# A graph transformer kernel: weight halves moved from GpSimd to VectorE, and counting interleaved with conditioning

**Profile.** The page is one execution under the profiler, slowest core; times in us unless marked ns, Lnnn a source line. Parts: engine busy times, 40 slices in busy tenths (PEclk is TensorE's granted clock), DMA queues, the critical chain, the costliest instruction groups (busy, mean ns, idle before and its releaser), DMA issues. The chain is left out here.

```text
span 2042.8 us, 33899 instructions
## 1 busy us (share of the span) xinstructions
PE 1931.2 (95%) x11664; PEld 1583.2 (78%) x11664; DVE 1369.0 (67%) x2790; ACT 788.6 (39%) x1525; POOL 498.7 (24%) x561
## 2 busy tenths in 40 slices
PE   5898999999999999999999999999999999999999
PEld 2455888898879889888897898888979988865543
DVE  6877558888775588887655888776578888740111
ACT  2222455555432255554223555442245554340000
POOL 1000243112362411214424212062241121510000
PEclk8999999999999999999999999999999999999999
DMA  4012453110300111202001110211031104210000
GB/s 131 25 49 50 139 155 119 35 35 25 113 17 35 60 36 35 59 25 88 31 31 50 48 57 24 80 34 42 23 83 36 35 25 126 67 49 0 1 21 30
DMA packets 50717, 108.34 MB, mean 53 GB/s; under 512 B 18143, under 2 KB 18195, under 8 KB 50608
## 3 DMA queue, kind: packets, MB, share of 16 engines
q1 hardware_dynamic: 50608, 106.87, 17.8%
HBM read 83.60 MB, written 23.25 MB: 52 GB/s over the span
## 5 line engine op out<-in xcount | busy, mean ns | idle before, releaser
L1437 PE MATMUL ps<-kT,qg 128*125 128x512 f32 (+1 forms) x1440 | 318.2, 366 | 13.8 <-DVE nmx L1128 11.4
L1437 PE MATMUL ps<-PT,V 125*128 125x250 f32 x2400 | 312.7, 284 | 1.6 <-DVE PT L1144 1.6
L1128 DVE CUSTOM_DVE_ANT_0 pbuf<-ps,bt 125x1250 f32<-125x1250 f32 x160 | 233.3, 1458 | 120.3 <-PE ps L1530 106.1
L1437 PEld LDWEIGHTS ps<-kT,qg 128*125 128x125 f32 x1440 | 249.6, 190 | 83.0 <-issue 19.0
L763 ACT ACTIVATE PT<-ps 125x500 fp32r<-125x500 f32 (+1 forms) x480 | 214.4, 520 | 238.3 <-PE ps L1530 238.2
L1437 PEld LDWEIGHTS ps<-PT,V 125*128 125x128 f32 x2400 | 289.5, 190 | 2.9 <-DVE PT L1144 2.9
L757 ACT ACTIVATE pbuf<-pbuf,nmx 125x1250 f32<-125x1250 f32 x160 | 214.9, 1343 | 170.2 <-DVE nmx L1128 170.2
L1144 DVE TENSOR_TENSOR PT<-ps,PT 125x500 fp32r<-125x500 f32 (+1 forms) x480 | 253.3, 583 | 2.0 <-ACT PT L763 1.8
L1530 PE MATMUL ps<-ident,pbuf 125*125 125x125 f32 x1600 | 203.3, 274 | 15.2 <-DVE pbuf L1137 15.2
L1530 PEld LDWEIGHTS ps<-ident,pbuf 125*125 125x125 f32 x1600 | 188.0, 189 | 18.2 <-DVE pbuf L1137 17.5
L516 POOL CAST qg<-qc 128x250 fp32r<-128x250 f32 x80 | 46.4, 580 | 471.7 <-PE ps L1437 469.3
(11 more groups left out here) (189 smaller groups left out, 2762.6 us busy)
## 6 DMA issues: line engine op xcount, KB each, us to landing
bt<-edge_bias_scratch SPq DMA_DIRECT2D x40, 546.9 KB
q_scratch<-qc SPq DMA_DIRECT2D x16, 500.0 KB, 2.6
qc<-q_scratch SPq DMA_DIRECT2D x16, 500.0 KB, 4.7
counts_scratch<-cblk SPq DMA_DIRECT2D x10, 546.9 KB
c_rows<-counts_scratch SPq DMA_DIRECT2D x10, 546.9 KB
edge_bias_scratch<-b_rows SPq DMA_DIRECT2D x10, 546.9 KB
counts<-counts_scratch SPq DMA_DIRECT2D x10, 546.9 KB
wm<-in_L_gnn_wo_dram SPq DMA_DIRECT2D x4, 1024.0 KB, 8.5
```

Of the source, the lines that this page charges most:

```text
L1128: v.tensor_tensor_reduce(out=P[:, u, :], in0=ps_S, in1=bt[:, u, :], scale=-1.0, scalar=FLOOR, op0=ALU.add, op1=ALU.min, accum_out=nmx[:, u ...
L1437: e = mm(out_, lhs(a), rhs(b), start=start and i == 0, stop=stop and i == 2)
```

**Old kernel.**

- median of 3 runs: 2042.19 us (2035.58 to 2043.1)
- profiled execution, its own time: 2044.91 us
- span of the profile: 2042.8 us
- busy PE / VectorE / ScalarE / GpSimd: 1931.2 (95%) / 1369.0 (67%) / 788.6 (39%) / 498.7 (24%) us
- granted PE clock, 40 to 60 us / 600 to 640 us: 0.64 / 0.96
- first layer's counting: about 16 to 191 us
- VectorE's lower half of a whole weight tensor, 128x2048 (L1013, L1102): 2.28 us
- PE waits for VectorE's norm (L1088 before L1459), whole span: 17.8 us in 9 waits
- PE waits for GpSimd's hT (L576), whole span: 7.6 us in 12 waits

**Computes.**

```python
def _cond_layer_norm(x, cond, sw, sb, bw, bb):
    xn = (x - mean(x)) * rsqrt(var(x) + EPS)
    return xn * (1.0 + cond @ sw + sb) + (cond @ bw + bb)

def _forward(x, edge_index, noise_levels, ...):
    freqs = arange(1, 33) * (2.0 * np.pi / 16)
    ph = noise_levels * freqs
    emb = concatenate([sin(ph), cos(ph)], axis=-1)
    cond = silu(emb @ f_w1 + f_b1) @ f_w2 + f_b2
    for i in range(4):
        y = _cond_layer_norm(x, cond, s1_w[i], s1_b[i], b1_w[i], b1_b[i])
        x = x + _sparse_attention(y, src, dst, wq[i], bq[i], wk[i], bk[i], wv[i], bv[i], wo[i], bo[i])
        y = _cond_layer_norm(x, cond, s2_w[i], s2_b[i], b2_w[i], b2_b[i])
        x = x + relu(y @ m_w1[i] + m_b1[i]) @ m_w2[i] + m_b2[i]
    return x

h = maximum(_layernorm(x), 0.0)
x = x + _forward(h, edge_index, node_vec1, ...)
h = maximum(_layernorm(x), 0.0)
return x + _gcn2(relu(_gcn1(h)))      # degrees and sums over the same edges
```

**Modification.** Five things are changed. The lower halves of the next layer's attention weights are made on VectorE (`split_next`), in four pieces of 128x512 a tensor, placed between the norm's steps of an MLP chunk, whose loop on VectorE is written out; GpSimd no longer makes them. `split_wo`, the output weights' halves on GpSimd, comes after the first two heads of the second chunk's q instead of before them. In the counting stage, the two small products of the conditioning are each made in three column pieces in a bank of their own, one piece ahead of each of tiles 1 to 6, with their evictions between ACT's evictions of counts; node statistics, norm steps and weight splits are spread over the tiles; the first layer norm is begun at tile 8. The number of trios ahead of a tile is a constant 0 for the first two tiles, and PE reads it apart from the tile's own number. At the end of the counting, the first scale and bias product comes ahead of the last transposes.

```diff
--- before.py
+++ after.py
@@ -474,14 +474,6 @@
             g.memset(lnS[:, :, :].bitcast(F32), 0.0).then_inc(s["consts"], 1)
             pool.wait_ge(s["consts"], CONSTS)
 
-            def split_wa(raw, l, n, i):
-
-                pool.wait_ge(s["wa_hi"], 3 * l + n + 1)
-                settled(pool)
-                for k in range(KD):
-                    e = g.tensor_tensor(wa[:, i, 1, k], raw[:, i, k], wa[:, i, 0, k].bitcast(F32), ALU.subtract)
-                e.then_inc(s["wa"], 1)
-
             def split_ln(i):
 
                 pool.wait_ge(s["ldLN"], 192 * (i + 1))
@@ -582,8 +574,13 @@
                 for h in range(H):
                     q_head(l, 0, h)
                 v_split(l, NC - 1)
-                split_wo(l)
-                with pool.Fori(0, NC - 1) as g_:
+                for h in range(H):
+                    pool.wait_ge(s["S"], UNITS * NC * l + 2 * h + 2)
+                    q_head(l, 1, h)
+                    if h == 1:
+                        split_wo(l)
+                attn_bias(l, 0)
+                with pool.Fori(1, NC - 1) as g_:
                     G = l * NC + g_
                     for h in range(H):
                         pool.wait_ge(s["S"], UNITS * G + 2 * h + 2)
@@ -606,10 +603,6 @@
                         mlp_bias(l, c + 1)
                     if last and c > 0:
                         add_x(c - 1)
-                    if c == 1:
-                        pool.wait_ge(s["wmS"], 2 * l + 2)
-                    if 0 < c < 4 and not (last and c > 1):
-                        split_wa(wa_raw, l + 1, c - 1, 0 if last else 3 - c)
 
             for i in range(2):
                 pool.wait_ge(s[f"cnt_out{i}"], NT * 16)
@@ -628,13 +621,19 @@
             act.wait_ge(s["emb_f"], 1)
             sc.activation(embT[:, :], phr[:, :], ACT.Sin, scale=6.2831850).then_inc(s["emb"], 1)
             act.wait_ge(s["consts"], CONSTS)
-            act.wait_ge(s["emb_h"], 3)
-            act.wait_ge(s["small_ld"], 16 * 5)
-            sc.activation(h1T[:, :], psf[0:C, ACC[1]:ACC[1] + N], ACT.Silu, bias=fb[:, 0:1]).then_inc(s["h1"], 1)
-            sc.preload_act_table_set("natural_log_exp_and_others")
-            act.wait_ge(s["cond_mm"], 3)
-            for a, b in COLS:
-                sc.activation(condT[0:C, a:b], psf[0:C, ACC[1] + a:ACC[1] + b], ACT.Identity, bias=fb[:, 1:2]).then_inc(s["condT"], 1)
+
+            def h1_out(i):
+
+                a, b = COLS[i]
+                act.wait_ge(s["emb_h"], i + 1)
+                act.wait_ge(s["small_ld"], 16 * 5)
+                sc.activation(h1T[:, a:b], ps[0:C, 7, 0:b - a], ACT.Silu, bias=fb[:, 0:1]).then_inc(s["h1"], 1)
+
+            def cond_out(i):
+
+                a, b = COLS[i]
+                act.wait_ge(s["cond_mm"], i + 1)
+                sc.activation(condT[0:C, a:b], ps[0:C, 7, 0:b - a], ACT.Identity, bias=fb[:, 1:2]).then_inc(s["condT"], 1)
 
             def count_out(t):
 
@@ -667,22 +666,18 @@
                 for i in (2, 1, 0):
                     sc.activation(wa[:, i, 0], wm[:, i], ACT.Copy).then_inc(s["wa_hi"], 1)
 
-            def node_relu():
+            def node_rsqrt():
 
                 act.wait_ge(s["i_st"], 2)
                 sc.activation(dis_a[:, :], mv_all[:, :, 1], ACT.Ln, bias=eps[:, :]).then_inc(s["i_st"], 1)
                 act.wait_ge(s["i_st"], 3)
                 sc.activation(dis0[:, :], dis_a[:, :], ACT.Exp, scale=-0.5).then_inc(s["i_st"], 1)
+
+            def node_relu():
+
                 act.wait_ge(s["i_st"], 9)
                 for t in range(NT):
                     sc.activation(z[:, t, :], z[:, t, :], ACT.Relu, bias=dis_b[:, t:t + 1], scale=dis[:, t:t + 1]).then_inc(s["z0"], 1)
-
-            count_out(0)
-            node_relu()
-            split_wa_hi()
-            for t in range(1, NT):
-                count_out(t)
-                blocks_out(t - 1)
 
             def rsqrt0(f):
 
@@ -690,6 +685,24 @@
                 sc.activation(lnv[:, :], mv[:, :, 1], ACT.Ln, bias=eps[:, :]).then_inc(s["lnv"], 1)
                 act.wait_ge(s["lnv"], f + 1)
                 sc.activation(r0[:, :], lnv[:, :], ACT.Exp, scale=-0.5).then_inc(s["r0"], 1)
+
+            count_out(0)
+            for t in range(1, NT):
+                if t <= 3:
+                    h1_out(t - 1)
+                elif t <= 6:
+                    cond_out(t - 4)
+                if t == 4:
+                    sc.preload_act_table_set("natural_log_exp_and_others")
+                    node_rsqrt()
+                if t == 6:
+                    node_relu()
+                if t == 8:
+                    rsqrt0(0)
+                count_out(t)
+                blocks_out(t - 1)
+                if t == 2:
+                    split_wa_hi()
 
             def front_relu(c):
 
@@ -861,7 +874,6 @@
                         if c < 3:
                             split_next(l, c, 2 - c, 64)
 
-            rsqrt0(0)
             blocks_out(NT - 1)
             layer(0, False, True)
             for l in range(1, L - 1):
@@ -957,7 +969,7 @@
                 ring = t % 2
                 first = dve.value_load(tab[0:1, t:t + 1], min_val=0, max_val=ECP - TRIO)
                 trios = dve.value_load(tab[0:1, NT + t:NT + t + 1], min_val=1, max_val=EC // TRIO + 1)
-                before = dve.value_load(tab[0:1, 2 * NT + t:2 * NT + t + 1], min_val=0, max_val=(EC // TRIO + 1) * NT)
+                before = 0 if t < 2 else dve.value_load(tab[0:1, 2 * NT + t:2 * NT + t + 1], min_val=0, max_val=(EC // TRIO + 1) * NT)
                 with dve.Fori(0, trios) as i:
                     used = dve.snap((before + i) * TRIO)
                     chunk0 = dve.snap((first + i * TRIO).with_bounds(min_val=0, max_val=ECP - TRIO))
@@ -984,16 +996,23 @@
                 v.tensor_scalar(cols[:, 0:L * KD], ps[:, 6, 0:L * KD], SCALE, None, ALU.mult)
                 v.tensor_copy(cols[:, L * KD:], ps[:, 6, L * KD:3 * L * KD + KD]).then_inc(s["cols"], 1)
 
-            def node_stats():
+            def node_stats(tiles):
 
                 dve.wait_ge(s["x_ld"], 32 * NT)
-                for t in range(NT):
+                for t in tiles:
                     e = v.bn_stats(stats_all[:, t, :], z[:, t, :])
-                e.then_inc(s["i_st"], 1)
+                if tiles[-1] == NT - 1:
+                    e.then_inc(s["i_st"], 1)
+
+            def node_aggregate():
+
                 dve.wait_ge(s["i_st"], 1)
                 for t in range(NT):
                     e = v.bn_aggr(mv_all[:, t, :], stats_all[:, t, :])
                 e.then_inc(s["i_st"], 1)
+
+            def node_rstd():
+
                 dve.wait_ge(s["i_st"], 4)
                 v.scalar_tensor_tensor(out=dis_a[:, :], in0=mv_all[:, :, 1], scalar=EPS, in1=dis0[:, :], op0=ALU.add,
                                        op1=ALU.mult).then_inc(s["i_st"], 1)
@@ -1027,18 +1046,6 @@
                 dve.wait_ge(s["condS0"], 1)
                 v.tensor_tensor(condS[64:64 + C + 1, :], condT[:, :], condS[0:C + 1, :].bitcast(F32), ALU.subtract).then_inc(s["condS"], 1)
 
-            columns()
-            embed()
-            one_hots(0)
-            node_stats()
-            one_hots(1)
-            cond_split()
-            one_hots(2)
-            for i in (2, 1, 0):
-                split_wa_lo(i)
-            for t in range(3, NT):
-                one_hots(t)
-
             def front_stats(f, c):
                 for u in range(2):
                     e = v.bn_stats(stats[:, u, :], tile_of(c, u))
@@ -1052,6 +1059,14 @@
             def tile_of(c, u):
                 i = 2 * c + u
                 return z[:, i, :] if isinstance(i, int) else z[:, bass.ds(i, 1), :].rearrange("p a d -> p (a d)")
+
+            def split_next(l, n, i, ks):
+
+                dve.wait_ge(s["wa_hi"], 3 * (l + 1) + n + 1)
+                for k in ks:
+                    e = v.tensor_tensor(wa[:, i, 1, k], wa_raw[:, i, k], wa[:, i, 0, k].bitcast(F32), ALU.subtract)
+                if ks[-1] == KD - 1:
+                    e.then_inc(s["wa"], 1)
 
             def front_norm(f, c):
 
@@ -1156,7 +1171,7 @@
                     dve.wait_ge(s["wo_mm"], 2 * G + u + 1)
                     v.tensor_tensor(tile_of(g_, u), ps_q[0:T, u, :], tile_of(g_, u), ALU.add).then_inc(s["zB"], 1)
 
-            def mlp_add(l, c, yT=yT):
+            def mlp_add(l, c, yT=yT, weights=()):
                 a = l * NC + c
                 for u in range(2):
                     dve.wait_ge(s["zm"], 2 * a + u + 1)
@@ -1164,6 +1179,8 @@
                     v.tensor_tensor(tile_of(c, u), ps_q[0:T, u, :], tile_of(c, u), ALU.add).then_inc(s["zC"], 1)
                     if u == 0:
                         yT_low(2 * NC * l + NC + c + 1, yT)
+                        if weights:
+                            split_next(l, *weights, (3,))
 
             def unit(G, k, last):
                 n = k + 2
@@ -1281,11 +1298,16 @@
                 split_m(l, 1)
```

(75 more changed lines are left out.)

**Predicted.** PE, busy 95% of the span, was taken as the bound, so time is won only where it waits or runs slowly. Counting 13, MLP 14.5 and output weights 1 sum to 28.5 us: 2042 becomes about 2013 us, range 1999 to 2028.

**Effect.** The kernel now needs 1.8% less time.

| | before | after |
|---|---|---|
| median | 2042.64 us (4 runs, 2035.58 to 2046.79) | 2003.62 us (4 runs, 2002.6 to 2005.4) |
| span of the profile | 2042.8 us | 2000.8 us |
| busy PE / VectorE / GpSimd | 1931.2 / 1369.0 / 498.7 us | 1916.7 / 1368.3 / 458.3 us |

The ratio is 0.9817, with a 95% interval of 0.9801 to 0.9834: the change made the kernel 39 us faster. I had predicted 2013 us (1999 to 2028).

What follows compares the result with a forecast made beforehand.

Steps and rivals of the forecast that it cites:

- The counting: Counting stage before the layers: VectorE's waits, the first norm's wait and smaller lumps of work together save about 13 us.
- the MLP stage: MLP chunks: taking the splits off GpSimd saves 18.6 us, VectorE's pieces cost 4 us, net about 14.5 us.
- the output weights: Attention's start: later halving moves 8 us of GpSimd work into the steady part, 0 to 4 us gained, 1 counted.
- VectorE's waits around the conditioning: Between tiles 0 and 1: VectorE waits 7.69 and 2.18 us; spreading over the tiles recovers about 8 us.
- the first norm: End of counting: making norm 0 before the last tile saves its 2.55 us wait.
- overlap and table reads: Counting tiles: smaller lumps of VectorE work and one table value fewer read by PE, an estimated 3 us.
- The last MLP chunk: Last chunk, three layers: PE's waits of 1.00 and 3.59 us and 1.6 us of slow clock go, 6.2 us each.
- The pieces on VectorE: MLP chunks: two pieces before the modulation exceed its 0.76 us slack, PE 0.4 us late, ten times, 4 us.
- a tenth chunk with pieces: Last layer's second chunk, counted among the ten chunks whose pieces make PE 0.4 us late each.
- The strongest counter-case: All ten MLP chunks: turn_y 3 us late each (30 us), counting gives only 8 us: 2046 us; slower given 0.03.

**Why the prediction was right, and where its sizes were off.**

The measured outcome, 2003.62 us after 2042.64, has two main causes. One is the counting stage, 19.5 us shorter in the profile, where PE no longer stands between its first two tiles while the conditioning is made. The other is the last MLP chunk of layers 1 to 3, 21.0 us shorter, where GpSimd's halving of weights had held up VectorE's norm and its own work on hT, and no longer stands in their way. I forecast faster, with 2013 us in a range of 1999 to 2028; the direction and both causes were right, and the sum fell 9 us short. Of the 42.0 us between the two profiles I had forecast 28.5. The counting brought 6.5 us more than forecast, the MLP stage 2.3, the output weights 2.4, and 2.3 us have no known cause. By the medians, VectorE's pieces alone took 20.6 us off the kernel before, which leaves about 18 of the 39 us for the counting and the output weights together.

**Counting: forecast 13 us, found 19.5 us.** This is the term that was mis-sized. The figure is good to about 2 us: in four kernels whose counting code was that of before, the same stretch came out between 1.9 us longer and 1.4 us shorter. I counted 8 us of VectorE's waits around the conditioning, 2.55 us for the first norm, and 3 us for overlap and table reads.
- The conditioning's part was larger than the waits. PE's count of tile 0 ended 4.3 us earlier (33.38 to 29.06 us), because the embedding work now follows it and one table value less is read, and tile 1 added 11.0 us more: PE began it at 35.39 instead of 50.18 us. I had read VectorE's idle time only, and not the distance between two stretches of PE's counting, which also held VectorE's node statistics (6.02 us) and the small products of the conditioning. Tiles 2 and 3 brought the gain up to 21.6 us.
- Some of it went back. The change takes none of VectorE's splits and norm steps away, and at the ninth tile, where the split of the conditioning (3.0 us) and the first norm now stand, PE waited 4.84 us for VectorE; by the end of the last tile the gain was 13.8 us.
- The clock was not in my sum for this stage. Before, PE waited 2.83 us ahead of its first transposes, and the first 48 products then took 8.62 us, with a granted clock of 0.74 over 190 to 210 us. After the change they took 5.87 us, at a granted clock of 1.00, the level of 2.4 GHz. This is in line with "TensorE: Matmul & The Clock Gate" of the Trainium skill, section "What's actually happening", by which the engine is throttled unless its activity releases it. Wait and clock together shortened the way from the last count to the second scale and bias product from 19.1 to 13.5 us. With the end of the counting put back alone, PE waited 2.83 us again, the 48 products took 7.38 us, and this way took 18.0 us, but 3.1 of the 4.5 us came back in the last two tiles; the times of the kernels did not differ measurably (ratios to before 0.9829 and 0.9817, with overlapping intervals). So most of the 19.5 us come from the work spread over the tiles, and little from the new end. The profiles bound this only to some us: that run's fourth tile ended at 84.1 us and the changed kernel's at 80.0, with the same code up to there. That it is the conditioning above all is read from the trace, where the gain arises around tile 1; no run changed the conditioning alone, and the smaller lumps of VectorE's work and the table value were not separated from it.

**The last MLP chunk: forecast 6.2 us in three layers, found 6.45, 7.21 and 7.36.** The mechanism was as read: before, GpSimd's 5.02 us of lower halves ran into VectorE's norm for the next layer, a norm step of 0.16 us took 6.50, PE waited 1.00 us for hT (the MLP's hidden values, whose lower halves GpSimd makes) and 3.59 us for the norm, and its next 12 products took 4.58 instead of 3.04 us. Two runs settle it. When GpSimd did the same work just behind the last chunk's hT, the three chunks gave back 6.45, 7.20 and 7.37 us, and the kernel took 2020.29 us beside 2041.74, as it did with the work on VectorE (2021.11). So the move to the other engine was not needed for the gain; leaving that place was. When GpSimd did memsets there instead, the norm was on time and PE did not wait for it, but waited 2.64 us for hT. So the norm is held up by GpSimd's halving, which reads SBUF, and not by memsets, which only write; and hT is held up by anything ahead of it in GpSimd's queue. "GPSIMD Engine Reference" of the Trainium skill, section "Key points", says that GpSimd shares its SBUF interfaces with VectorE, and that VectorE instructions with two SBUF inputs, or in a 2-port mode, contend with it; the trace agrees (6.50 us for 0.16), while the batch statistics just before, with one input, kept their 1.29 us beside GpSimd's additions.

**The pieces on VectorE: forecast 4 us over ten chunks, found 2.0 us over nine.** They delay each chunk by 0.20 to 0.25 us and not 0.4. I put the whole overhang of the two pieces before the modulation on PE; half of it was covered.

**The last layer: missed.** I counted its second chunk as a tenth chunk with pieces, at 0.4 us. There ScalarE makes the upper half only behind its work on the same chunk, so that VectorE stood 6.67 us in front of it, with the norm behind it in the same in-order queue, PE waited 5.79 us, and the stretch became 8.4 us longer. A stall of 6.2 us in the next stretch, where GpSimd's lower halves had been, went away, so 2.2 us net were lost. With this one tensor made a chunk later the stretch fell from 21.56 to 13.07 us and the kernel took 1993.15 us in one run, beside 2038.09 of the kernel before.

**Output weights later: forecast 1 us, found 3.4 us.** Alone it brought 2.2 to 2.4 us in each of layers 2 to 4. At the attention's start a VectorE scaling took 1.62 instead of 0.87 us beside GpSimd's halving, and PE, waiting for it, had nothing else to do there; its wait was 2.05 instead of 1.31 us, and its next 9 products took 3.46 instead of 1.96. Further on the scaling is stretched too (1.01 to 1.28 us), without a new wait on PE. In the changed kernel 0.3, 0.8 and 2.3 us showed: in layers 2 and 3 the first units won 2.2 us and the sixth gave 1.6 and 1.4 us back, with a granted clock of 0.86 over those units in the second layer, against 1.00 in the kernel with this part alone. Two more kernels with the same attention code kept 1.9, 0.7 and 0.8 us, and 1.9, 0.7 and 0.7, so the total was much the same, but the layers that lost were others. Kernels without this part also differed from before there, mostly by up to 0.4 us a layer, and once each by 1.4 us less and 1.2 us more, so the 3.4 us are good to 1 or 2 us.

**The strongest counter-case** was that the pieces and hT hold each other up, 3 us in each chunk. The pieces were stretched (1.81 us for two where I had counted 1.14, 0.66 us for one), but this cost 0.2 us a chunk.

**What to carry to other kernels.**

Work moved off a helper engine is worth what it collided with, and not its busy time: look for the short step that got long beside it, and first try the same work one place later. Before an in-order engine gets a wait inside a critical chain, look in every layer, the last one above all, at when the producer makes what it waits for. And in a stage between two engines, measure the gap on the engine that bounds it, and add the slow clock behind the gap.

**What was not expected of the hardware.**

A VectorE step on 125x2 elements was held up 6.3 us beyond its 0.16 us, until GpSimd had nothing more in its queue: it is listed from 591.69 to 598.19 us, and GpSimd ran without a gap of 0.1 us from 587.59 to 598.17 us, over several instructions, the last of them a cast with one input. In layers 2 and 3 the same step took 6.15 us each. Beside memsets of GpSimd the same step kept its 0.16 us in all three layers, although the step two further on, with one input, went from 0.17 to 0.53 us. And after a wait of 1.8 us on PE at the attention's start, the changed kernel lost 1.6 and 1.4 us to slower matmuls in layers 2 and 3 and only 0.1 us in layer 4, with the same instructions; in two other kernels with these instructions the loss fell in layers 3 and 4.
